# Attention bias products issued between the value-key sums, and each step's first up products issued ahead of the attention products, on TensorE

## The chip, the cores and the metric

The kernel runs on one core of one Trainium2 chip. The metric is the device time of one execution in microseconds (us), and the number to predict is the median of several runs. Matrix work runs on TensorE (PE; its weight loads are listed as PEld), element-wise work on VectorE (DVE), ScalarE (ACT) and GpSimd (POOL), and SyncE (SP) issues loads. Each engine works through its own instructions in the order in which they were written, and waits on semaphores that other engines count up.

## The reference

The input x is 8 x 1024 tokens of 128 numbers in float32. Three blocks are applied one after the other, each on a layer norm of x and each added to x:

```python
x = x + 0.5 * ffn(layernorm(x))
x = x + attention(layernorm(x))
x = x + 0.5 * ffn(layernorm(x))
```

`ffn` is a mixture of 16 experts of width 176, of which each token uses its best two, plus one shared expert of width 352 that all tokens use: `silu(x @ sw1 + sb1) * (x @ sw3 + sb3) @ sw2 + sb2`. `attention` is linear attention with 16 heads of 8 features:

```python
q, k, v = (split(x @ W + b) for W, b in ((Wq, bq), (Wk, bk), (Wv, bv)))
q, k = elu(q) + 1, elu(k) + 1
kv = einsum('bhnd,bhnf->bhdf', k, v)        # one 128x128 matrix, block diagonal, per batch row
out = einsum('bhnd,bhdf->bhnf', q, kv)
return out.reshape(b, n, d) @ Wp + bp
```

## The kernel before

The program is five stages with barriers between them: `front(0)` (first layer norm, routing and shared expert), `experts(0)`, `front(1)` (attention, then second layer norm, routing and shared expert), `experts(1)` and `combine`. The change is in `front(1)`, which takes the stretch from about 419 to 706 us of the profiled span.

`front(1)` treats the eight batch rows as groups of 1024 tokens. A group is two chunks of 512 tokens, and a chunk is four tiles of 128. Each engine has its order of work written out by hand; a step `step_1(s)` works on several groups at once: the attention of group a = s + 1, the gate of group s, and the shared expert of group s - 1. In front of the steps stands `opening()`, with the attentions of groups 0 and 1 and no shared expert yet. The step s = 1 treats group 2 in the order of the opening, and its shared expert follows the gate; the steps s = 2 to 6 treat groups 3 to 7 with `between` = None; from s = 7 on there is no attention.

The attention of a group on TensorE (`attention`, near L1270) issues:

- `queries(a, 0)` and `(a, 1)` (L1224), `keys(a, 0)` to `(a, 3)` (L1236): features from the transposed rows. ACT takes exp and copies v, and DVE finishes the feature map (`phi_k`, L622, counts `kvmr`).
- `values_keys(a, 0)` to `(a, 3)` (L1246): sums of v by k in the bank `p_b`. Each waits for its `phi_k`.
- `project(a)` (L1252): after `heads_only` on DVE (L630) has cut the sum down to the heads' blocks, the product with Wp. ACT copies it to `kvp` (`projected`, L1010, counts `kvpr`).
- `attend(a, 0)` and `(a, 1)` (L1256 to L1266): for each chunk one bias product of ones by bp, 128x512 (L1259), which opens the accumulation in bank `p_r[2 + h]`, and then eight recorded products of `phq` by `kvp` (L1264) into the same bank. DVE adds the result to x (`attended`, L636, counts `x3r`).

The shared expert follows in units m = 6 (s - 1) + i, i = 0 to 5. `ups(m)` (L1154) is two groups of three 512-column products into the banks `p_hg`, which are the same four banks as `p_r`. Unit i = 0 uses banks 0 and 1, and waits for `kvmr` (the keys in those banks have been read) and for `lo`, from the step before. Unit i = 1 uses banks 2 and 3 and waits for `x3r`: both attention products have been read by DVE. ACT makes silu of the first group (L946), and DVE multiplies (`gates(m)`, L561). `downs(m - 2)` (L1168) is eight recorded products; it waits for `gates(m - 2)`. In a step with i = 0, `count(s)` (L1118, L1121) comes behind `downs`. It waits for the expert mask of the group, which DVE makes in `hot(s)` (L499, L504).

DVE's order in the steps s = 2 to 6 around the attention is: `heads_only`, `indices(s)`, `attended(a, 0)`, `attended(a, 1)`, `hot(s)`, `gates(m)`, `moments` (L429), `gates(m + 1)`, `variances`, `outs` of the chunk before (L571), `sums`, `places` (L509 to L532), `gates(m + 2)`, `shifts`, `residual` (L579, L583), `gates(m + 3)`, `moments_a` (L591), `gates(m + 4)`, `outs` of this chunk (L571), and more. On TensorE `downs(m + 3)` waits for that last `outs`. ACT's order is `projected`, `exps(s)`, a table load, `silus(m)`, with four row scalings around it.

`places(s)` gives POOL the slots for the sends of the group's rows (16 indirect DMAs a group), and `rewrite` on DVE waits for the first half of them to land.

Of the kernel before, what the change touches and what calls it, by code (L numbers as in the profile page):

```python
# [75 lines left out]
def wait(eng, sem, value):  # L76

    if not (isinstance(value, int) and value <= 0):
        eng.wait_ge(sem, value)
# [60 lines left out]
def front(nc, k, sb, ps, n, xa, xs, w=None, ys=None):  # L140

    with phase(nc) as sem, ExitStack() as ctx:
# [96 lines left out]
        with nc.Block(no_gpsimd_drain=True) as block:  # L239
# [861 lines left out]
            def _(pe):  # L1101
                def gating_mm(g):
                    if g == 0 and n == 0:
                        pe.wait_ge(gate_in, 32)
                    pe.wait_ge(xtr, place_of["gate", 2 * g + 1] + 1)
                    wait(pe, based, g)
                    for i in range(GT):
                        last = pe.matmul(p_g[:, i * E:(i + 1) * E],
                                         xt[(2 * g + i // CHUNK) % 4][:, i % CHUNK * P:
                                                                      (i % CHUNK + 1) * P],  # L1110
                                         k.gw[:], start=True, stop=True)
                    last.then_inc(gate, 1)
# [23 lines left out]
                def ups(m):  # L1136
                    c, f = divmod(m, 3)
                    if not 0 <= c < CHUNKS:
                        return
                    o, wd = FEAT[f]  # L1140
                    if f == 0:
                        pe.wait_ge(lo, c + 1)
                    for g in range(2):
                        user, a = 2 * m + g - NH, m // 6 + 2
                        if n == 0 or m % 6 > 1 or a >= GROUPS:
                            wait(pe, (silu, aa)[user % 2], user // 2 + 1)
                        elif m % 6 == 0:
                            pe.wait_ge(kvmr, 4 * a + 3 + g)
                        else:
                            pe.wait_ge(x3r, 2 * a + 1 + g)  # L1150
                        cols = slice(g * SH + o, g * SH + o + wd)
                        parts = ((k.sw13h, xth), (k.sw13h, xtl), (k.sw13l, xth))
                        for q, (w_, x_) in enumerate(parts):
                            last = pe.matmul(p_hg[(2 * m + g) % NH][0:wd], w_[:, cols],  # L1154
                                             x_[c % NX][:], start=q == 0, stop=q == 2)
                        last.then_inc((up_h, up)[g], 1)

                def downs(m):
                    c, f = divmod(m, 3)
                    if not 0 <= c < CHUNKS:  # L1160
                        return
                    wd = 97 if f == 2 else P
                    pe.wait_ge(aa, m + 1)
                    if f == 0:
                        wait(pe, outr, c - NZ + 1)
                    for q in range(CHUNK):
                        tok = slice(q * P, (q + 1) * P)
                        last = pe.matmul(p_z[c % NZ][:, tok], gated[c % 2][0:wd, f, tok],  # L1168
                                         k.sw2[0:wd, f], start=f == 0 and q == 0, stop=f == 2,
                                         skip_group_check=True)  # L1170
                    last.then_inc(down, 1)
# [46 lines left out]
                def queries(g, h):  # L1218
                    pe.wait_ge(xtr, place_of["attention", 2 * g + h] + 1)
                    if g >= 3:  # L1220
                        pe.wait_ge((silu, aa)[h], 6 * (g - 3) + 5)
                    else:
                        wait(pe, kvmr, 4 * (g - 1) + 3 + h)
                    pe.matmul(p_r[h][:], k.wqkv[:, 0:D], xt_a[h][:], start=True, stop=True  # L1224
                              ).then_inc(qmm, 1)

                def keys(g, r):
                    if r >= 2:
                        pe.wait_ge(qmr, 2 * g + r - 1)
                    elif g >= 3:  # L1230
                        pe.wait_ge((silu, aa)[r], 6 * (g - 3) + 6)
                    else:
                        wait(pe, x3r, 2 * (g - 1) + r + 1)
                    for i in range(2):
                        q = (2 * r + i) % CHUNK
                        last = pe.matmul(p_r[(2 + r) % 4][:, i * 2 * D:(i + 1) * 2 * D],  # L1236
                                         xt_a[r // 2][:, q * P:(q + 1) * P], k.wqkv[:, D:3 * D],
                                         start=True, stop=True)
                    last.then_inc(kvmm, 1)

                def values_keys(g, r):
                    pe.wait_ge(kvmr, 4 * g + r + 1)
                    if r == 0:
                        wait(pe, kvpr, g)
                    for i in range(2):
                        last = pe.matmul(p_b[:, 0:D], v[r % 2][:, i], phk[r % 2][:, i],  # L1246
                                         start=r == 0 and i == 0, stop=r == 3 and i == 1)
                    last.then_inc(vtkr, 1)

                def project(g):  # L1250
                    pe.wait_ge(kvtr, g + 1)
                    pe.matmul(p_b[:, D:2 * D], kvt[:], k.wp[:], start=True, stop=True  # L1252
                              ).then_inc(kvpmm, 1)

                def attend(g, h):
                    pe.wait_ge(kvmr, 4 * g + 1 + h)  # L1256
                    pe.wait_ge(kvpr, g + 1)
                    pe.wait_ge(qmr, 2 * g + h + 1)
                    pe.matmul(p_r[2 + h][:], k.onesr[:],  # L1259
                              k.bp[:].unsqueeze(1).to_broadcast([P, CHUNK, D]), start=True,  # L1260
                              stop=False, skip_group_check=True)
                    for i in range(CHUNK):
                        tok = slice(i * P, (i + 1) * P)
                        last = pe.matmul(p_r[2 + h][:, tok], phq[h][:, tok], kvp[:], start=False,  # L1264
                                         stop=True, skip_group_check=True)
                    last.then_inc(omm, 1)  # L1266

                def attention(a, between=None, c=0):
                    queries(a, 0)
                    queries(a, 1)  # L1270
                    keys(a, 0)
                    keys(a, 1)
                    if between is None:
                        gating_mm(a - 1)
                    values_keys(a, 0)
                    keys(a, 2)
                    values_keys(a, 1)
                    keys(a, 3)
                    if between is not None:
                        between(c)  # L1280
                    values_keys(a, 2)
                    values_keys(a, 3)
                    project(a)
                    if between is not None:
                        between(c + 1)
                    attend(a, 0)
                    attend(a, 1)

# [10 lines left out]
                def step_1(s):  # L1299
                    a, f = s + 1, s + 1  # L1300
                    turning, attending, gating = (g < GROUPS for g in (s + 2, a, s))
                    if s == 1:
                        attention(a, turn, 2)
                        gating_mm(s)
                    elif attending:
                        attention(a)
                    elif gating:
                        gating_mm(s)
                    for i in range(6):
                        m = 6 * (s - 1) + i  # L1310
                        ups(m)
                        downs(m - 2)
                        if i == (1 if s == 1 else 0) and gating:
                            count(s)
                        if i in (1, 2) and turning:
                            turn_a(2 * (s + 2) + i - 1)
                        if i == 4 and s == GROUPS - 1:
                            table()
                        if i == 4:
                            turn(2 * f)  # L1320
                        if i == 5:
                            turn(2 * f + 1)
# [278 lines left out]
```

## Time and profile before

| | |
|---|---|
| median of 3 runs | 945.28 us (945.28 to 947.96) |
| profiled execution | 946.02 us, of which the recorded span is 944.3 us |
| mean granted TensorE clock over the span | 0.941 of full speed |
| busy in the span | PE 788.2 us (83%), DVE 581.1 (62%), POOL 567.7 (60%), ACT 469.5 (50%) |
| the bias products, L1259 | 16, 468 to 775 ns each |
| the attention products, L1264 | 128 records, 270 to 422 ns each |

The profile is one execution. A row of the timeline gives the start in us, the busy time of the merged instructions, the engine, the line, what is written and read, and how many records were merged. In brackets stands how long the engine sat idle just before and who released it. Ends of matmuls are modelled, and neighbouring matmuls overlap; the distance between two starts is the safer number. `f_phg` in the rows is the set of four banks `p_hg` and `p_r`; `f_pb` is `p_b`.

### The profile page before, as it was taken

Reading aid. Unit: us, or ns where it says so; the run is one execution under the profiler, and the core shown is the slowest. Engines: PE = TensorE matmul, PEld = TensorE weight load, DVE = VectorE, ACT = ScalarE, POOL = GpSimd, SP = SyncE. Lnnn points to the kernel's source line nnn. Section 1 sums busy time; section 2 is a strip of 40 time slices with the busy share of each in tenths; the row PEclk is TensorE's granted clock in tenths of the full one; section 3 lists DMA queues with packets and bytes.
Section 4 is the critical chain, followed back from the end, with each engine's and each line's share of the span. In section 5 each row is a group of like instructions: output and inputs, shape, how many; then the busy total and the mean of one; then the engine's idle time right before and its main releaser. Section 6 shows DMA issues by size and latency. Waiting matters only on the chain. (4 is left out here: it accounts for less than half of the span.)

```text
span 944.3 us, 20435 instructions
## 1 busy us (share of the span) xinstructions
PE 788.2 (83%) x5348; PEld 703.0 (74%) x5349; DVE 581.1 (62%) x2146; ACT 469.5 (50%) x968; POOL 567.7 (60%) x585
## 2 busy tenths in 40 slices
PE   2899999896999999936678999999878999999910
PEld 2577777676999999924566777788767999999910
DVE  7688786643555555537658877766644555555535
ACT  2455566423555555515457667674424555555500
POOL 1376777772777776751156667654653777776730
PEclk9999999987999999977889999999998999999965
DMA  9921221132333333334112211110133333333349
GB/s 280 155 65 55 69 69 60 53 95 64 104 101 104 101 104 103 97 113 141 51 35 79 60 55 46 32 38 29 47 85 78 102 106 103 102 104 97 91 180 380
DMA packets 83816, 90.45 MB, mean 96 GB/s; under 512 B 20391, under 2 KB 69421, under 8 KB 82733
## 3 DMA queue, kind: packets, MB, share of 16 engines
q1 hardware_dynamic: 64046, 45.41, 19.0%
q0 software_dynamic: 17408, 35.95, 11.3%
q10 hardware_dynamic: 2304, 8.39, 2.2%
q8 instruction: 27, 0.44, 0.2%
q14 instruction: 31, 0.25, 0.1%
HBM read 47.45 MB, written 44.37 MB: 97 GB/s over the span
## 5 line engine op out<-in xcount | busy, mean ns | idle before, releaser
L1408 POOL DMA_INDIRECT ys<-e_y,e_x x288 | 275.8, 958 | 134.0 <-issue 86.8
L354 POOL DMA_INDIRECT xs<-f_xrow,f_slot x256 | 260.7, 1018 | 130.0 <-issue 74.1
L1527 PE MATMUL e_py<-w,e_at 97*128 (+1 forms) x1152 | 152.1, 274 | 0.0
L1527 PEld LDWEIGHTS e_py<-w,e_at 97*128 97x128 f32 (+1 forms) x1152 | 139.9, 191 | 0.1
L1432 DVE TENSOR_TENSOR e_a<-e_pu,e_sil 128x352 f32<-128x352 f32 x144 | 75.6, 525 | 97.5 <-ACT e_sil L1458 97.5
L1439 DVE TENSOR_SCALAR e_y<-e_py,e_x 128x128 f32<-128x128 f32 x288 | 87.8, 347 | 57.7 <-PE e_py L1527 57.4
L1168 PEld LDWEIGHTS f_pz<-sw,f_gated 128*128 128x128 f32 (+1 forms) x768 | 100.8, 193 | 15.3 <-DVE f_gated L561 5.2
L1458 ACT ACTIVATE e_sil<-e_pu 128x352 f32<-128x352 f32 x144 | 66.9, 464 | 90.3 <-PE e_pu L1504 90.3
L1502 PE MATMUL e_pu<-w13h,e_xth 128*128 x288 | 107.2, 372 | 0.0
L946 ACT ACTIVATE f_sil<-f_phg,sb 128x512 f32<-128x512 f32 (+1 forms) x96 | 65.1, 685 | 83.1 <-PE f_phg L1154 77.7
L1168 PE MATMUL f_pz<-sw,f_gated 128*128 128x128 f32 (+1 forms) x768 | 102.2, 277 | 3.7 <-DVE xa L571 3.6
L1452 ACT ACTIVATE e_xth<-e_px 128x256 fp32r<-128x256 f32 x144 | 55.4, 385 | 98.9 <-PE e_px L1491 98.9
L561 DVE SCALAR_TENSOR_TENSOR f_gated<-f_phg,sb,f_sil 128x512 f32<-128x512 f32 (+1 forms) x96 | 71.5, 746 | 44.3 <-ACT f_sil L946 36.8
L1154 PE MATMUL f_phg<-f_xth,sw13h 128*128 128x512 f32 (+1 forms) x192 | 88.3, 460 | 7.9 <-ACT f_sil L946 6.3
L1503 PE MATMUL e_pu<-w13l,e_xth 128*128 x288 | 94.1, 327 | 0.0
L1504 PE MATMUL e_pu<-w13h,e_xtl 128*128 x288 | 94.1, 327 | 0.0
L1464 ACT ACTIVATE e_at<-e_pa 96x512 f32<-96x512 f32 x144 | 85.6, 594 | 1.6 <-PE e_pa L1514 1.6
L1514 PE MATMUL e_pa<-ident,e_a 128*96 128x128 f32 x576 | 86.2, 272 | 0.0
L1154 PE MATMUL f_phg<-f_xtl,sw13h 128*128 128x512 f32 (+1 forms) x192 | 77.4, 403 | 0.0
L1154 PE MATMUL f_phg<-f_xth,sw13l 128*128 128x512 f32 (+1 forms) x192 | 77.2, 402 | 0.0
L1491 PE MATMUL e_px<-ident,e_x 128*128 128x128 f32 x288 | 57.7, 282 | 19.0 <-DMA e_x<-xs 15.1
L1514 PEld LDWEIGHTS e_pa<-ident,e_a 128*96 128x96 f32 x576 | 67.2, 125 | 5.1
(168 smaller groups left out, 1328.3 us busy)
## 6 DMA issues: line engine op xcount, KB each, us to landing
e_x<-xs SPq DMA_DIRECT2D x288, 65.0 KB
f_yt<-ys SPq DMA_DIRECT2D x16, 512.0 KB, 4.1
c_yt<-ys SPq DMA_DIRECT2D x8, 1024.0 KB, 10.1
ys<-e_y,e_x POOLq DMA_INDIRECT x288
xa<-in_attn_x ACTq DMA_DIRECT2D x8, 512.0 KB, 10.0
xs<-f_xrow,f_slot POOLq DMA_INDIRECT x256, 2.4
out<-xa ACTq DMA_DIRECT2D x8, 512.0 KB
f_raw<-in_ffn_w SPq DMA_DIRECT2D x32, 88.0 KB
```

The source lines that it names most:

```text
L354: pool.indirect_dma_start(xs, bass.IndirectOffsetOnAxis(slot[:, q, i:i + 1], 0), xrow[:, i, :], None).then_inc(done, 16)
L1154: last = pe.matmul(p_hg[(2 * m + g) % NH][0:wd], w_[:, cols], x_[c % NX][:], start=q == 0, stop=q == 2)
L1168: last = pe.matmul(p_z[c % NZ][:, tok], gated[c % 2][0:wd, f, tok], k.sw2[0:wd, f], start=f == 0 and q == 0, stop=f == 2, skip_group_check ...
L1408: pool.indirect_dma_start(ys, bass.IndirectOffsetOnAxis(xin[r][:, t, D:D + 1].bitcast(I32), 0), y[r][:, t, :], None).then_inc(sent[r], 16)
L1432: dve.tensor_tensor(a[r][:], p_u[r][:, :, INTER:UP], sil[r][:], ALU.mult).then_inc(aa, 1)
L1439: last = dve.tensor_scalar(y[s][:, t], p_y[j % 2][:, t * D:(t + 1) * D], xin[s][:, t, D + 1:D + 2], None, ALU.mult)
L1464: act.activation(at[r][0:A0], p_a[0:A0], ACT.Copy).then_inc(turned, 1)
L1502: pe.matmul(o, xth[r][:, tok], k.w13h[:, cols], start=True, stop=False)
L1503: pe.matmul(o, xth[r][:, tok], k.w13l[:, cols], start=False, stop=False)
L1504: last = pe.matmul(o, xtl[r][:, tok], k.w13h[:, cols], start=False, stop=True)
L1514: last = pe.transpose(p_a[0:A0, q * P:(q + 1) * P], a[r][:, t, o:o + A0], k.ident[:])
L1527: last = pe.matmul(p_y[r][:, t * D:(t + 1) * D], at[r][0:rows_, q], w2, start=c == 0, stop=c == 1, skip_group_check=True)
```

## The change

`attend` is split. `bias_of(g, h)` holds its first wait and the bias product, and `attend` keeps the waits for `kvpr` and `qmr` and the products by `kvp`. `attention` calls `bias_of(a, 0)` between `values_keys(a, 2)` and `values_keys(a, 3)`, and `bias_of(a, 1)` behind `values_keys(a, 3)`, for all eight groups. In the steps s = 2 to 6 it also calls `ups(6 (a - 2))`, which is `ups(6 (s - 1))`, behind `project(a)` and ahead of the two `attend`; `step_1` leaves that call out of its loop there. No other engine's order is touched, and no instruction is added or taken away.

```diff
-                def attend(g, h):
+                def bias_of(g, h):
                     pe.wait_ge(kvmr, 4 * g + 1 + h)
-                    pe.wait_ge(kvpr, g + 1)
-                    pe.wait_ge(qmr, 2 * g + h + 1)
                     pe.matmul(p_r[2 + h][:], k.onesr[:],
                               k.bp[:].unsqueeze(1).to_broadcast([P, CHUNK, D]), start=True,
                               stop=False, skip_group_check=True)
+
+                def attend(g, h):
+                    pe.wait_ge(kvpr, g + 1)
+                    pe.wait_ge(qmr, 2 * g + h + 1)
                     for i in range(CHUNK):
...
                     values_keys(a, 2)
+                    bias_of(a, 0)
                     values_keys(a, 3)
+                    bias_of(a, 1)
                     project(a)
                     if between is not None:
                         between(c + 1)
+                    else:
+                        ups(6 * (a - 2))
                     attend(a, 0)
                     attend(a, 1)
...
                         m = 6 * (s - 1) + i
-                        ups(m)
+                        if i > 0 or s == 1 or not attending:
+                            ups(m)
                         downs(m - 2)
```

## Rows read from the trace of the kernel before

**Rows 1.** Windows: busy us and records per engine, granted clock, DMA share, GB/s.

```profile
500.00:640.00 140.00, 131.63 (x831) 109.92 (x832) 107.48 (x460) 96.42 (x204) 95.40 (x88) 1.00 0.17 53
```

**Rows 2.** Timeline of PE, attention of group 5, step s = 4.

```profile
583.01 0.71 PE L1246 MATMUL f_pb<-f_phk,f_v 128*128 128x128 f32 x4 [0.60 <-DVE f_phk L622]
584.11 0.49 PE L1252 MATMUL f_pb<-wp_s,f_kvt 128*128 128x128 f32 x2 [0.39 <-DVE f_kvt L630]
585.01 0.47 PE L1259 MATMUL f_phg<-bp_s,onesr 128*128 128x512 f32 x1 [0.41 <-issue]
585.32 1.05 PE L1264 MATMUL f_phg<-f_kvp,f_phq 128*128 128x128 f32 x8
586.13 0.48 PE L1259 MATMUL f_phg<-bp_s,onesr 128*128 128x512 f32 x1
...
587.25 0.48 PE L1154 MATMUL f_phg<-f_xth,sw13h 128*128 128x512 f32 x1
...
588.73 1.05 PE L1168 MATMUL f_pz<-sw,f_gated 128*128 128x128 f32 x8
589.62 0.22 PE L1118 MATMUL f_pg<-f_mask,tri 128*128 128x128 bf16 x1
...
589.96 0.48 PE L1154 MATMUL f_phg<-f_xth,sw13h 128*128 128x512 f32 x1
```

**Rows 3.** Timeline of ACT, same step.

```profile
584.64 0.28 ACT L1010 ACTIVATE f_kvp<-f_pb 128x128 f32<-128x128 f32 x1 [2.13 <-PE f_pb L1252]
...
588.23 0.69 ACT L946 ACTIVATE f_sil<-f_phg,sb 128x512 f32<-128x512 f32 x1 [0.19 <-PE f_phg L1154]
```

**Rows 4.** Timeline of DVE, same step.

```profile
587.54 0.69 DVE L636 TENSOR_TENSOR xa<-f_phg,xa 128x512 f32<-128x512 f32 x1 [0.43 <-PE f_phg L1264]
...
588.66 0.23 DVE L504 TENSOR_TENSOR f_mask<-f_onehot 128x128 bf16<-128x128 bf16 x1
588.99 0.75 DVE L561 SCALAR_TENSOR_TENSOR f_gated<-f_phg,sb,f_sil 128x512 f32<-128x512 f32 x1
589.66 1.63 DVE L429 BATCH_NORM_STATS2 f_st<-xa 128x6 f32<-128x128 f32 x8
591.70 0.75 DVE L561 SCALAR_TENSOR_TENSOR f_gated<-f_phg,sb,f_sil 128x512 f32<-128x512 f32 x1 [0.41 <-ACT f_sil L946]
...
599.28 1.63 DVE L591 BATCH_NORM_STATS2 f_sta<-xa 128x6 f32<-128x128 f32 x8
600.83 0.73 DVE L561 SCALAR_TENSOR_TENSOR f_gated<-f_phg,sb,f_sil 128x512 f32<-128x512 f32 x1
601.48 0.67 DVE L571 SCALAR_TENSOR_TENSOR xa<-f_pz,xa 128x512 f32<-128x512 f32 x1
```

**Rows 5.** Timeline of PE, end of the same step.

```profile
602.30 1.13 PE L1168 MATMUL f_pz<-sw,f_gated 128*128 128x128 f32 x8 [0.23 <-DVE xa L571]
```

**Rows 6.** Timeline of DVE, attentions of groups 0, 1 and 2.

```profile
447.81 1.27 DVE L636 TENSOR_TENSOR xa<-f_phg,xa 128x512 f32<-128x512 f32 x2
...
465.76 0.69 DVE L636 TENSOR_TENSOR xa<-f_phg,xa 128x512 f32<-128x512 f32 x1 [1.07 <-PE f_phg L1264]
...
491.74 0.69 DVE L636 TENSOR_TENSOR xa<-f_phg,xa 128x512 f32<-128x512 f32 x1 [3.70 <-PE f_phg L1264]
```

**Rows 7.** Timeline of PE, group 2: value-key sums 2 and 3, first bias.

```profile
486.55 1.16 PE L1246 MATMUL f_pb<-f_phk,f_v 128*128 128x128 f32 x8 [1.69 <-DVE f_phk L622]
...
489.40 0.78 PE L1259 MATMUL f_phg<-bp_s,onesr 128*128 128x512 f32 x1
489.97 1.73 PE L1264 MATMUL f_phg<-f_kvp,f_phq 128*128 128x128 f32 x8
```

**Rows 8.** Timeline of PE, attention of group 7, step s = 6.

```profile
644.54 0.47 PE L1259 MATMUL f_phg<-bp_s,onesr 128*128 128x512 f32 x1 [0.41 <-issue]
...
648.40 0.48 PE L1154 MATMUL f_phg<-f_xth,sw13h 128*128 128x512 f32 x1
```

**Rows 9.** Timeline of DVE, behind the gate of the last group.

```profile
692.95 0.17 DVE L542 SCALAR_TENSOR_TENSOR f_xrow<-f_rec,f_wtop 128x4 f32<-128x4 f32 x1 [5.11 <-DMA xs<-f_xrow,f_slot]
```

## The prediction

> **What bounds the kernel now.** I read the page's slices first (TensorE busy in nine tenths of most slices, and the change lies in the second front stage), then the windows of that stage, then the timelines of one step engine by engine. In the stretch of the full steps TensorE is busy 131.63 of 140 us at the full 2.4 GHz (granted clock 1.00) [rows 1]. That alone doesn't make it the bound, since five steps of about 30 us each repeat the same few stalls, and the question is which engine closes the loop.
>
> In the attention of group 5 TensorE stands still three times: 0.60 us before the last value-key sum (it waits for DVE), 0.39 before `project` (DVE again), and 0.41 before the first bias product [rows 2]. The last is labelled "issue", but ACT finishes `kvp` at 584.64 + 0.28 = 584.92 [rows 3], and the bias starts at 585.01, 0.09 later: it is the wait for `kvpr`, which stands ahead of the bias although the bias doesn't need it. I use 0.09 as the time from an end to the start that it releases.
>
> Behind the attention the loop runs through DVE. `gates(m + 1)` starts at 591.70 after an idle 0.41, released by ACT's silu, which comes from `ups(m + 1)` of 589.96 on TensorE. From there to `outs` at 601.48 no row of DVE has an idle time; the rows at 600.83 and 601.48 are the last of that chain [rows 4]. `downs(m + 3)` waits for this `outs` (0.23 idle) and starts at 602.30 [rows 5]. TensorE has little to spare in between: its units follow each other without a gap. So TensorE's front half of a step and DVE's back half make the period, and they meet at `gates(m + 1)`. What the change is worth in a step is how much earlier that one instruction starts.
>
> **The bias products, part one.** Between two neighbours on TensorE a bias product costs 585.32 - 585.01 = 0.31 us [rows 2]. `bias_of(a, 0)` fits into the 0.60 and `bias_of(a, 1)` into the 0.39; their wait for `kvmr` is one that a value-key sum ahead of them has passed already, so nothing new waits. The cover is DVE's `phi_k` and `heads_only`. If the cover were gone each would cost its 0.31 there and save it later, which is zero. The banks differ from `p_b`, so the running sum isn't touched.
>
> For the openings the cover and the end differ by group:
> - Group 0: both bias products are covered, but the first `attended` on DVE (447.81, two merged, no idle) isn't released by TensorE; DVE is late by itself [rows 6]. I count 0. It could be as much as 0.62 if the next queries were awaited, but DVE's norms stand between.
> - Group 1: DVE idles 1.07 for the product [rows 6]. Two times 0.31 = 0.62 goes straight to it, and statistics, gate and routing follow on DVE.
> - Group 2: DVE idles 3.70 for it [rows 6]. Here the value-key sums 2 and 3 run as one row of eight records [rows 7], so `bias_of(a, 0)` stands uncovered and costs 0.31. The first bias product was at half clock: 489.97 - 489.40 = 0.57, its row busy 0.78 against 0.47 [rows 2, 7]. With the second at 0.31 the saving is 0.57 + 0.31 - 0.31 = 0.57. If the clock stays low over different work, it is 0.31.
>
> Sum of the openings: 0.62 + 0.57 = 1.19 us, with bounds 0.9 and 1.8.
>
> **The up products, part two.** Work it from `project`, which starts at 584.11 and isn't moved. Let the first up product start x later. Then:
> - six up products: 588.73 - 587.25 = 1.48;
> - the first attention product without its bias: 586.13 - 585.32 = 0.81;
> - from the first record of the second attention product (586.13 + 0.31 = 586.44) to DVE's second `attended` at 587.54: 1.10 [rows 2, 4].
>
> That `attended` starts at 584.11 + x + 3.39. The mask starts 588.66 - 587.54 = 1.12 behind it and takes 0.23 [rows 4]. Now comes the new stall. TensorE has only `downs` (589.62 - 588.73 = 0.89) between the attention and `count`, where before it also had the six up products. `count` waits for the mask: 0.09 for the release, 0.34 from `count` to `ups(m + 1)` (589.96 - 589.62), 1.74 from there to `gates(m + 1)` (591.70 - 589.96) [rows 2, 4]. Together 584.11 + x + 3.39 + 1.35 + 0.09 + 0.34 + 1.74 = 591.02 + x, against 591.70. The step gains 0.68 - x.
>
> DVE's own order gives nearly the same: from the second `attended` 1.12 to the mask, at most 0.33 to `gates(m)`, 0.67 to the moments, and 1.55 for these (600.83 - 599.28, the same eight statistics), 3.67 in all, or 591.17 + x [rows 4]. Today's 0.33 holds a wait for silu, which ends at 588.92; ACT stood idle 0.19 before it [rows 3], so that silu comes earlier once its up product does. I take the path over `count`.
>
> For x the trace has no row. Both waits of `ups` (`lo`, and the `kvmr` that the value-key sums have passed) are long satisfied. A follower on TensorE starts about 0.24 before the modelled end of the row ahead (586.13 against 585.32 + 1.05 = 586.37); `project` ends at 584.60, so x is at least 0.25 [rows 2]. At most it is 0.90, the start of today's bias. I take 0.40, near the low end, since the rows show no cost of a satisfied wait in a running queue and here some of it is exposed. So 0.68 - 0.40 = 0.28 a step. The ends are +0.43 and -0.22 (-0.37 if DVE's order decides).
>
> So of the 1.40 us of idle time, and of two bias products and six up products that find a place in it, most comes back as a bubble: `downs` ends at 584.51 + 1.48 + 1.62 + 0.89 = 588.50 and `count` starts at 584.51 + 3.39 + 1.35 + 0.09 = 589.34, 0.84 of nothing. The 0.28 then passes through DVE's unbroken chain to `outs` and to the next step. Step 6 starts from the same places; its half-clock stretch (below) I leave as it is. Five steps: 1.40 us.
>
> **Through to the end.** The last group's rows are sent behind its slots, and DVE then waits 5.11 us for a send to land before it can finish the stage [rows 9]. Slots come from `places`, behind `gates(m + 1)`, so the gain passes. Nothing of SP's or POOL's order moves.
>
> Sum: 1.19 + 1.40 = 2.59 us. The profiled execution goes from 946.02 to 943.4. It lies 0.74 above the median of the runs, and the same difference puts the median at 945.28 - 2.59 = 942.7.
>
> **Rivals.**
> - *The steps give nothing.* Both waits and weight load are exposed behind `project`, x is 0.7 or DVE's order decides; the openings alone stay: 945.28 - 1.19 = 944.1. For it: the two paths to `gates(m + 1)` are within 0.15. Against: x of 0.7 is more than the row of `project` itself.
> - *The half-clock stretch of step 6 goes.* From the first bias to the first up product this step took 648.40 - 644.54 = 3.86 us, where step 4 took 587.25 - 585.01 = 2.24 [rows 2, 8]: 1.62 us for a drop to 1.2 GHz behind the three closely spaced stalls. The change fills them. Then 942.7 - 1.6 = 941.1. Against: the stretch may come again at another place.
> - *Slower: the clock falls in the new bubble.* The 0.84 before `count` is longer than any stall of rows 2, and where the clock falls behind it a step pays about 1.62. Two falls (3.24) eat the whole gain, four make 945.28 - 2.59 + 6.48 = 949.2. For it: step 6 shows that stalls of 0.4 to 0.6 can be enough. Against: the idle time of a step falls in total, and steps 2 to 5 kept 1.00 with 1.40 of it in a row [rows 1, 2].
>
> The Trainium skill, "TensorE: Matmul & The Clock Gate", section "A second HAM failure mode: psum-queue depth-cycling", says that frequent small idles between groups of matmuls alone can make the clock swing between its levels; by that rule the third rival is the one to fear. The trace bears it out for one step in five.
>
> **How the numbers follow.** Forecast as worked out: 0.50. Steps give nothing: 0.20. Step 6 freed: 0.22. Slower: 0.08. A measurement of this kernel tells about 0.3%, 2.8 us, from no change, so "faster" begins below 942.4, just under my forecast. Of the forecast's 0.50 I put 0.20 beyond it (x of 0.25 alone adds 0.75), and with step 6 freed faster has 0.42. The same: 0.30 + 0.20 = 0.50. Slower: 0.08. The range goes from 940.0 (step 6 freed and x at its low end: 941.1 - 0.75, and some more) to 945.4 (x near 0.9 in the steps: 945.28 - 1.19 + 1.1).
>
> **What would show it.** Right: the bias rows between the value-key sums with no shift of `project`; the first up product about 0.40 behind `project`; an idle of about 0.8 before `count`, released by the mask; `gates(m + 1)` 0.3 earlier counted from `project`; a period of 29.7 us. Wrong: no idle before `count` (then a step gains about 1 us, and the whole 6), a second `attended` more than 0.7 later than now counted from `project`, or new windows with a granted clock under 1.00 between 500 and 640 us.

## The result, and the profile after

The changed kernel takes 942.67 us (median of 19 runs, 937.44 to 946.15); the kernel before, run beside it, takes 946.99 (19 runs, 943.49 to 950.33). The ratio is 0.9954 with a 95% interval of 0.9940 to 0.9967: 4.4 us faster, between 3.1 and 5.7. The forecast was a gain of 2.59 and a time of 942.7. That the time agrees to the tenth is luck: the gain is 1.8 us larger than forecast, and before took 1.7 us more in this comparison than the 945.28 from which the forecast was counted. The profiled execution took 942.32 us (span 940.6) against 946.02 (span 944.3), at a mean granted clock of 0.940 against 0.941.

First the windows of the changed kernel: the stretch of [rows 1], the first 5 us of group 2's attention, and the first 5 us behind `project` in steps 2 to 6 (columns as in [rows 1]).

```profile
500.00:640.00 140.00, 133.30 (x845) 111.11 (x844) 105.84 (x463) 95.49 (x201) 96.05 (x89) 1.00 0.17 54
487.17:492.17 5.00, 5.00 (x41) 4.74 (x42) 1.68 (x3) 0.88 (x2) 3.78 (x5) 1.00 0.18 57
521.34:526.34 5.00, 4.55 (x32) 4.10 (x32) 3.52 (x25) 4.45 (x11) 3.84 (x4) 1.00 0.16 53
550.96:555.96 5.00, 4.56 (x32) 4.11 (x32) 3.52 (x25) 4.44 (x11) 3.84 (x4) 1.00 0.18 57
580.59:585.59 5.00, 4.56 (x32) 4.10 (x32) 3.55 (x25) 4.45 (x11) 3.84 (x4) 1.00 0.16 53
610.23:615.23 5.00, 4.56 (x32) 4.10 (x32) 3.54 (x25) 4.45 (x11) 3.84 (x4) 1.00 0.17 53
639.39:644.39 5.00, 4.56 (x32) 4.11 (x32) 3.51 (x25) 2.55 (x5) 2.15 (x3) 1.00 0.12 40
```

The full clock is granted in all five attentions, step 6 too, where before the clock fell [rows 8]. The starts of `project` lie 29.62 to 29.64 us apart in the first four rows of steps (30.00 before), and 29.16 from the fourth to the fifth (29.53 before).

TensorE in the attention of group 5, the answer to [rows 2] and [rows 5]. The bias is now line 1257, and both attention products stand in one row of 16 records.

```profile
578.65 0.48 PE L1257 MATMUL f_phg<-bp_s,onesr 128*128 128x512 f32 x1
579.50 0.71 PE L1246 MATMUL f_pb<-f_phk,f_v 128*128 128x128 f32 x4 [0.36 <-DVE f_phk L622]
579.96 0.47 PE L1257 MATMUL f_phg<-bp_s,onesr 128*128 128x512 f32 x1
580.59 0.49 PE L1252 MATMUL f_pb<-wp_s,f_kvt 128*128 128x128 f32 x2 [0.15 <-DVE f_kvt L630]
580.83 0.48 PE L1154 MATMUL f_phg<-f_xth,sw13h 128*128 128x512 f32 x1
582.31 1.95 PE L1266 MATMUL f_phg<-f_kvp,f_phq 128*128 128x128 f32 x16
584.09 1.06 PE L1168 MATMUL f_pz<-sw,f_gated 128*128 128x128 f32 x8
585.70 0.23 PE L1118 MATMUL f_pg<-f_mask,tri 128*128 128x128 bf16 x1 [0.55 <-DVE f_mask L504]
586.06 0.48 PE L1154 MATMUL f_phg<-f_xth,sw13h 128*128 128x512 f32 x1
598.42 1.13 PE L1168 MATMUL f_pz<-sw,f_gated 128*128 128x128 f32 x8 [0.23 <-DVE xa L571]
```

The idle of 0.60 ahead of the last value-key sum has become 0.36, the 0.39 ahead of `project` 0.15, and the 0.41 behind it is filled. A new idle of 0.55 stands before `count`, released by the mask. The wait of `downs(m + 3)` for `outs` is as it was, 0.23.

DVE in the same step, the answer to [rows 4]:

```profile
584.29 0.69 DVE L636 TENSOR_TENSOR xa<-f_phg,xa 128x512 f32<-128x512 f32 x1 [0.20 <-PE f_phg L1266]
585.42 0.23 DVE L504 TENSOR_TENSOR f_mask<-f_onehot 128x128 bf16<-128x128 bf16 x1
585.57 0.74 DVE L561 SCALAR_TENSOR_TENSOR f_gated<-f_phg,sb,f_sil 128x512 f32<-128x512 f32 x1
586.23 1.64 DVE L429 BATCH_NORM_STATS2 f_st<-xa 128x6 f32<-128x128 f32 x8
587.81 0.75 DVE L561 SCALAR_TENSOR_TENSOR f_gated<-f_phg,sb,f_sil 128x512 f32<-128x512 f32 x1
688.60 0.17 DVE L542 SCALAR_TENSOR_TENSOR f_xrow<-f_rec,f_wtop 128x4 f32<-128x4 f32 x1 [5.62 <-DMA xs<-f_xrow,f_slot]
```

Counted from `project`, `gates(m + 1)` starts at 587.81 - 580.59 = 7.22 instead of 591.70 - 584.11 = 7.59 [rows 2, 4]: 0.37 earlier, and now without an idle time. The last row answers to [rows 9]: the wait for the last sends is still there, 5.62 instead of 5.11.

### The profile page after: what moved, and what is told of

Same layout as the page of the kernel before. It is cut to its first block and busy times, and to the rows that moved or that the text cites. A ratio compares the mean times of both kernels' runs of the same rounds, so it can differ in the third digit from the quotient of the medians.

```text
span 940.6 us, 20435 instructions
## 1 busy us (share of the span) xinstructions
PE 785.1 (83%) x5348; PEld 699.7 (74%) x5349; DVE 580.3 (62%) x2146; ACT 470.5 (50%) x968; POOL 568.9 (60%) x585
## 6 DMA issues: line engine op xcount, KB each, us to landing
c_yt<-ys SPq DMA_DIRECT2D x8, 1024.0 KB, 10.4
```

## The experiments

For each, where a step's work starts behind `project` (us; steps with no disturbance, all alike within 0.05; worked out from the starts of the rows), the period of the steps, and from `project` of group 2 to that of group 3 (here and below, "period" is the time from one `project` to the next). Each ratio and its interval are those on record for runs taken beside each other; they are not the quotient of the two medians. The comparisons differ in the time of before (medians 946.45 for e1 to e4, 953.76 for e5, e7 and e8, 948.84 for f1), so times in us from different comparisons are not to be set against each other:

| kernel | 2nd `attended` | mask | `gates(m)` | `gates(m+1)` | period | group 2 to 3 |
|---|---|---|---|---|---|---|
| before | 3.43 | 4.55 | 4.88 | 7.59 | 30.00 | 35.99 |
| changed | 3.70 | 4.83 | 4.98 | 7.22 | 29.63 | 34.17 |
| bias only | 2.94 | 4.07 | 4.67 | 7.12 | 29.54 | 34.16 |
| ups only | 4.17 | 5.29 | 5.44 | 7.68 | 30.09 | 36.02 |
| late count | 3.70 | 4.83 | 4.98 | 7.18 | 29.57 | 35.86 |
| half ups | 3.01 | 4.15 | 4.67 | 6.88 | 29.28 | 34.16 |
| bias only + late count | 2.95 | 4.07 | 4.67 | 6.88 | 29.28 | 34.17 |
| half ups + ACT order | 3.01 | 4.18 | 4.32 | 6.57 | 28.97 | 34.18 |

The last column holds the clock as well. At 35.99 and 36.02 a half-clock stretch lies over group 2's attention; at 35.86 it lies 23.7 us behind `project` of group 2; in the other rows it lies 10.2 to 10.4 us behind it. No profile is without one in this place, so what the last kind costs isn't known.

**e1_bias_only: the bias move alone.** Against the changed kernel:

```
-                    else:
-                        ups(6 * (a - 2))
...
-                        if i > 0 or s == 1 or not attending:
-                            ups(m)
+                        ups(m)
```

> The bias products stand between the value-key sums as in the changed kernel, but all six up products stay behind the attention products. Theory A (the two parts work against each other: the bias move gives all of the gain, and the up products ahead hold back the attention products and with them DVE's second attended and the mask): the second attended starts 2.9 us behind project (before 3.43, changed 3.70), no idle before count, gates(m + 1) 7.13 behind project (before 7.59, changed 7.22), so a step of about 29.5 us against 30.0 before and 29.63 changed; whole kernel 3.5 us under before and equal to or up to 0.5 under the changed one. Rival B (the up products in the hole are what gains): a step of 29.9 us or more, kernel only 1.2 to 2 us under before.

Measured: 941.04 us, ratio 0.9932 (0.9911 to 0.9952). TensorE behind `project` (581.83):

```profile
582.69 2.05 PE L1266 MATMUL f_phg<-f_kvp,f_phq 128*128 128x128 f32 x16 [0.37 <-ACT f_kvp L1010]
586.86 0.22 PE L1118 MATMUL f_pg<-f_mask,tri 128*128 128x128 bf16 x1
```

The wait for `kvp` is open again (0.37) and `count` waits for nothing. Yet the steps are shorter than with both parts. The bias move alone is the whole gain of a step, and 0.09 more.

**e2_ups_only: the up products alone.** Against the changed kernel:

```
 def attend(g, h):
...
+    bias_of(g, h)
...
-                    bias_of(a, 0)
...
-                    bias_of(a, 1)
```

> The up products stand ahead of the attention products in steps 2 to 6, but each bias product stays directly ahead of its attention products. Theory A: the second attended comes 4.3 us behind project, an idle of about 0.8 before count, released by the mask, gates(m + 1) 7.8 behind project, a step of 30.2 us, kernel 1 us slower than before (ratio 1.001, not to be told from 1). Rival B: a step of 29.6 to 29.7 us and the kernel 2 us under before.

Measured: 945.12 us, ratio 0.9980 (0.9964 to 0.9995). TensorE, then DVE (`project` at 582.96):

```profile
588.53 0.23 PE L1118 MATMUL f_pg<-f_mask,tri 128*128 128x128 bf16 x1 [0.55 <-DVE f_mask L504]
```

```profile
587.12 0.69 DVE L636 TENSOR_TENSOR xa<-f_phg,xa 128x512 f32<-128x512 f32 x1 [0.43 <-PE f_phg L1267]
```

The `attended` comes 4.17 behind `project` instead of 3.43, the stall before `count` is there, and a step is 0.09 longer. The two parts add up: the ups ahead cost 0.09 with or without the bias move (29.63 - 29.54; 30.09 - 30.00), and the bias move gives 0.46 with or without them. The steps came as theory A had them, within 0.15 us; the whole kernel did not, since it is 0.2% faster than before with longer steps. That is the first sign of something that the step's sum doesn't hold.

**e3_half_ups: only the first three up products ahead.** Against the changed kernel:

```
-                def ups(m):
+                def ups(m, halves=(0, 1)):
...
-                    for g in range(2):
+                    for g in halves:
...
-                        ups(6 * (a - 2))
+                        ups(6 * (a - 2), (0,))
...
-                        if i > 0 or s == 1 or not attending:
-                            ups(m)
+                        ups(m, (1,) if i == 0 and s > 1 and attending else (0, 1))
```

> As the changed kernel, but only the first three of the six up products stand ahead of the attention products, which fills the 0.66 us between the earliest start behind project (0.24) and the landing of kvp (0.90) and no more. Theory A: second attended 3.0 behind project, idle before count under 0.1, but ACT's silu can't start before 3.96 behind project (kvp copy, exps, a row scaling and the table load stand ahead of it), so gates(m) comes at 4.7 and gates(m + 1) at 6.95: a step of 29.35 us, kernel 1.4 us under the changed one. If ACT doesn't bind, 6.53 and 28.95 us. Rival B: more of the six products behind the hole makes a step longer than 29.63.

Measured: 938.46 us, ratio 0.9908 (0.9883 to 0.9933). TensorE, then ACT (`project` at 580.63):

```profile
580.87 0.47 PE L1154 MATMUL f_phg<-f_xth,sw13h 128*128 128x512 f32 x1
581.65 1.95 PE L1266 MATMUL f_phg<-f_kvp,f_phq 128*128 128x128 f32 x16
585.07 0.23 PE L1118 MATMUL f_pg<-f_mask,tri 128*128 128x128 bf16 x1
```

```profile
583.28 1.28 ACT L946 ACT_TABLE_LOAD   x1
584.58 0.69 ACT L946 ACTIVATE f_sil<-f_phg,sb 128x512 f32<-128x512 f32 x1
```

Three products last 581.65 - 580.87 = 0.78 us and cover the wait for `kvp`. The attention products start 1.02 behind `project` instead of 1.72 (582.31 - 580.59), the mask comes 0.68 earlier and `count` has no wait. Now ACT binds: its silu for `gates(m)` starts right behind a table load of 1.28, and e7 below shows it by moving that silu. Its median is the lowest of the four versions of its comparison (e1 to e4).

**e4_late_count: `count` behind the second up products.** Against the changed kernel:

```
+                        late = s > 1 and attending
+                        if i == 1 and late:
+                            count(s)
                         downs(m - 2)
-                        if i == (1 if s == 1 else 0) and gating:
+                        if i == (1 if s == 1 else 0) and gating and not late:
```

> As the changed kernel, but in steps 2 to 6 count stands behind the six products of ups(m + 1), so that its wait for the mask no longer holds TensorE. Theory A (DVE's own order from the second attended is as long as the path over count): the idle before count goes, ups(m + 1) starts 0.9 us earlier against project, and gates(m + 1) stays at 7.2 behind project; a step stays at 29.6 us, kernel within 0.5 us of the changed one. Rival C (the new stall before count is what limits the gain, as the prediction's sum took it): gates(m + 1) at 6.4 to 6.7 and a step of 28.8 to 29.1 us, kernel 3 us under the changed one.

Measured: 941.80 us, ratio 0.9936 (0.9917 to 0.9955); TensorE (`project` at 583.53), then DVE:

```profile
587.85 0.48 PE L1154 MATMUL f_phg<-f_xth,sw13h 128*128 128x512 f32 x1
589.33 0.23 PE L1118 MATMUL f_pg<-f_mask,tri 128*128 128x128 bf16 x1
```

```profile
587.24 0.69 DVE L636 TENSOR_TENSOR xa<-f_phg,xa 128x512 f32<-128x512 f32 x1 [0.20 <-PE f_phg L1266]
590.72 0.73 DVE L561 SCALAR_TENSOR_TENSOR f_gated<-f_phg,sb,f_sil 128x512 f32<-128x512 f32 x1
```

The up products come 4.32 behind `project` instead of 5.47, the stall is gone, and the period falls by 0.06 only. From the second `attended` to `gates(m + 1)` DVE needs 590.72 - 587.24 = 3.48 us of its own work, and that was the other path all along. In the changed kernel both paths end within 0.1 us of each other (7.22 with the wait for the mask, 7.18 without). From group 2 to 3 this kernel took 35.86, although its bias products are moved: a half-clock stretch at 512.2 to 515.6 us lies there.

**e5_bias_late_count: e1 and e4 together.** 

> The bias products moved, all six up products behind the attention products, and count behind ups(m + 1) in steps 2 to 6. With the bias move alone, TensorE's path over count sets gates(m + 1) at 7.12 behind project, and this takes count's 0.34 out of it. Theory (three paths meet at gates(m + 1): TensorE 6.79, DVE's order 6.5, ACT's silu behind its table load 6.95, of which the last decides): gates(m) at 4.67 as before, gates(m + 1) at 6.9, a step of 29.3 us. Rival (ACT doesn't bind): 6.8 and 29.2 us or less.

Measured: 942.83 us, ratio 0.9902 (0.9875 to 0.9928; before took 953.76 in this comparison). DVE, `project` at 580.21:

```profile
584.88 0.75 DVE L561 SCALAR_TENSOR_TENSOR f_gated<-f_phg,sb,f_sil 128x512 f32<-128x512 f32 x1 [0.37 <-ACT f_sil L946]
587.10 0.73 DVE L561 SCALAR_TENSOR_TENSOR f_gated<-f_phg,sb,f_sil 128x512 f32<-128x512 f32 x1
```

The same 6.88 and 29.28 as with half the ups, by another way: with `attended` early, ACT's silu sets the step (an idle of 0.37 for it).

**e7_half_ups_act: e3, and on ACT the first silu ahead of the rows.** Against e3:

```
-                    if turning:
+                    if s == 1:
...
-                    silus(m)
-                    if turning:
...
-                    silus(m + 1)
+                        silus(m + 1)
+                    else:
+                        silus(m)
+                        if turning:
+                            rows_a(2 * (s + 2))
+                        silus(m + 1)
+                        if turning:
+                            rows_a(2 * (s + 2) + 1)
```

> As the kernel with three up products ahead of the attention products (step 29.28 us), and on ACT in the steps from 2 on the first silu stands ahead of the two row scalings instead of between them. Theory (there ACT's silu at 3.95 behind project holds gates(m) at 4.67): silu at 2.4, gates(m) at 4.3 right behind the mask, gates(m + 1) at 6.53, as the last of these steps shows already where there is no row scaling; a step of 28.9 us and a kernel 1.5 us faster than that one. Rival: the row scalings come later and hold the transposes on TensorE or turned rows on ACT; a step of 29.3 us or more.

Measured: 942.65 us, ratio 0.9885 (0.9859 to 0.9911). ACT, then DVE (`project` at 585.03):

```profile
587.44 0.69 ACT L946 ACTIVATE f_sil<-f_phg,sb 128x512 f32<-128x512 f32 x1
```

```profile
589.35 0.74 DVE L561 SCALAR_TENSOR_TENSOR f_gated<-f_phg,sb,f_sil 128x512 f32<-128x512 f32 x1
591.60 0.75 DVE L561 SCALAR_TENSOR_TENSOR f_gated<-f_phg,sb,f_sil 128x512 f32<-128x512 f32 x1
```

The silu starts 2.41 behind `project` instead of 3.95, no gate waits for it, and a step takes 28.97, as the theory had it. In the whole kernel the further gain isn't shown: the ratio to before is 1.15% under 1, but its interval overlaps with that of e3 (0.9883 to 0.9933), and its 942.65 us are those of the changed kernel, in a comparison in which before took 953.76.

**e8_openings_only: the bias moved for groups 0 to 2 alone.** The core of the edit, against the changed kernel (and `ups` put back as in e1):

```
+                    if g > 2:
+                        bias_of(g, h)
...
+                    if between is not None:
+                        bias_of(a, 0)
```

> The bias products are moved in groups 0 to 2 alone; steps 2 to 6 are those of the kernel before. Theory: steps of 30.0 us; from project of group 2 to project of group 3 34.2 us, as in the changed kernel (before 36.0), of which 0.9 us are work and 0.9 a half-clock stretch that no longer lies over the attention; kernel 2.0 us faster than before. Rival (the forecast's own sum): 35.1 us there and a kernel 1.2 us faster.

Measured: 949.92 us, ratio 0.9985 (0.9962 to 1.0009); from group 2 to 3 it took 35.85, not 34.2, and the 2.0 us didn't come. That miss has a row to it: the half-clock stretch had moved from the attention to 510.7 to 514.1 us, as in e4. Three of the five later attentions lost clock too:

```profile
522.82:527.82 5.00, 4.63 (x21) 4.30 (x22) 2.29 (x21) 3.39 (x8) 3.59 (x4) 0.66 0.16 53
554.42:559.42 5.00, 4.63 (x30) 4.08 (x31) 3.69 (x25) 4.28 (x10) 3.84 (x4) 1.00 0.17 57
584.42:589.42 5.00, 4.63 (x21) 4.30 (x22) 2.26 (x20) 3.39 (x8) 3.84 (x4) 0.66 0.16 53
616.05:621.05 5.00, 4.63 (x30) 4.09 (x31) 3.72 (x25) 4.28 (x10) 3.84 (x4) 1.00 0.17 53
645.56:650.56 5.00, 4.63 (x21) 4.23 (x22) 2.42 (x21) 1.86 (x4) 2.15 (x3) 0.67 0.12 40
```

For the openings it is inconclusive. But it asks how often the old order loses the clock, and the next runs answer that.

**f1_filler: the kernel before with two useless bias products between the value-key sums of steps 2 to 6.** Their banks are started anew by the real ones. Against before (`bias_of` as in the change):

```
 def attend(g, h):
     pe.wait_ge(kvpr, g + 1)
     pe.wait_ge(qmr, 2 * g + h + 1)
+    bias_of(g, h)
...
+                    if between is None:
+                        bias_of(a, 0)
                     values_keys(a, 3)
+                    if between is None:
+                        bias_of(a, 1)
```

> The order of the kernel before, and in steps 2 to 6 two bias products more, in the places to which the change moves them; the ones ahead of the attention products stay and start the banks anew, so the added ones are work for nothing that only fills the stalls. Theory D (the half-clock stretches over the attention of steps 2 to 6, 5 in 15 such steps of the old order and none in 30 of the orders with the bias products between the sums, come from the idle time that the bias products fill): steps stay at 30.0 us, none of the five is a step of 31.6, and the kernel is 1.5 to 2.7 us faster than before although it does more. Rival E (where the stretches fall is chance, or depends on the step's length): stretches come as in the kernel before, and the ratio is 1.000 or above.

Measured: 946.02 us (12 runs) against 948.84, ratio 0.9978 (0.9965 to 0.9991). More work, and 2.1 us faster. Its attentions:

```profile
523.16:528.16 5.00, 4.63 (x30) 4.09 (x31) 3.77 (x25) 4.28 (x10) 3.83 (x4) 1.00 0.16 53
583.13:588.13 5.00, 4.63 (x30) 4.09 (x31) 3.70 (x25) 4.27 (x10) 3.83 (x4) 1.00 0.16 53
642.65:647.65 5.00, 4.63 (x30) 4.09 (x31) 3.71 (x25) 2.54 (x5) 2.10 (x3) 1.00 0.12 40
```

The first, third and fifth are shown; the other two are at 1.00 as well. The periods are 29.98 to 30.00, and 29.52 for the last, as before: the fillers saved no work, and the clock is what is left to explain the gain. The runs' own records go the same way: over the whole span the mean granted clock was 0.938 in the 12 runs with the filler and 0.934 in the 17 of before beside them. They don't say where in the span it was gained.

**f2_filler_again, c1_before_again, c3_before_third, c2_after_again: the same kernels, profiled once more.**

> The kernel with the added bias products once more, for the count of steps: again five of 30.0 us by theory D, one or two of 31.6 by rival E.

> The kernel before once more, for its profile. If the half-clock stretch over group 2's attention (488.0 to 491.4 us in the profile before) belongs to the old order of work there, it stands there again; if it falls where it likes, it is gone or elsewhere. The step stays at 30.0 us, and the stretch in step 6 (645.0 to 648.4) may or may not return.

> The kernel before a third time. Theory D: of its five steps one or two are 1.6 us longer than 30.0. Rival E: none, as chance would also allow.

> The changed kernel once more, for its profile. Theory D: five steps of 29.63 us, none lengthened by a half-clock stretch over its attention; project of group 2 to project of group 3 34.2 us. Rival E: one of the five about 1.6 us longer, as in two profiles of the kernel before.

Call an attention low when the 5 us behind its `project` have a granted clock under 1.00. Measured: the filler again (948.35 us) has no low attention in five; before again has one, in group 4 (945.31 us), and the third time one, in group 7 (945.74 us):

```profile
551.71:556.71 5.00, 4.58 (x21) 4.24 (x22) 2.26 (x20) 3.39 (x8) 3.85 (x4) 0.66 0.16 53
```

```profile
643.12:648.12 5.00, 4.58 (x21) 4.28 (x22) 2.26 (x20) 1.85 (x4) 2.12 (x3) 0.66 0.12 40
```

The changed kernel again (942.86 us) has none. One of its steps took 29.98 and not 29.63, with the full clock throughout; DVE waited longer there for a send (in the first profile 1.96 at this place), which is the likely cause:

```profile
544.79 0.17 DVE L542 SCALAR_TENSOR_TENSOR f_xrow<-f_rec,f_wtop 128x4 f32<-128x4 f32 x1 [2.59 <-DMA xs<-f_xrow,f_slot]
```

Counted over all profiles, for steps 2 to 6: with the old order (before three times, openings only) the clock fell in 6 of 20 attentions. Each fall began 0.9 to 1.7 us behind `project`; in the three that have another step behind them the period is 31.60 to 31.63 instead of 30.00. With the filler the clock fell in 0 of 10, with the bias moved (seven profiles) in 0 of 35, with the ups only in 0 of 5. At 6 in 20, ten attentions in a row escape by chance about once in 35 times, so the filler's ten alone are thin; the 45 in which the first two stalls are shortened are not. Each profile of before had exactly one, about 1.6 us an execution. The filler's 2.1 (0.9 to 3.3) agrees with it.

The gain of the filler rests on its 12 timed runs. Its two profiles don't show it: the second front stage, from DVE's first sum (L579) to the first expert product, took 287.4 and 289.9 us in them and 287.5 to 288.7 in those of before. Part of the reason stands in group 2, where the filler changes nothing. The rows are windows, first of before, then before again, then the filler again:

```profile
488.10:493.10 5.00, 5.00 (x29) 4.86 (x29) 0.93 (x2) 0.88 (x2) 3.78 (x5) 0.67 0.18 57
487.07:492.07 5.00, 5.00 (x41) 4.73 (x41) 1.38 (x2) 0.87 (x2) 3.78 (x5) 1.00 0.19 57
486.30:491.30 5.00, 5.00 (x29) 4.81 (x29) 0.86 (x2) 0.88 (x2) 3.78 (x5) 0.66 0.18 56
510.60:514.00 3.40, 3.40 (x13) 2.94 (x14) 2.03 (x11) 0.56 (x2) 2.70 (x3) 0.50 0.38 141
```

The filler again has two half-clock stretches between the groups 2 and 3 and took 37.71 us there. Counted over all profiles, the attention of group 2 is low in 5 of 6 with the bias in its old place in the opening (before three times, filler twice, ups only) and in 0 of 8 with the bias moved there. But in those eight the stretch isn't gone, it lies later: in six 10.2 to 10.4 us behind `project`, in two (e4, e8) 23.7 us behind it, and these two pay 1.7 us for it (35.86 and 35.85 against 34.17).

## Why the prediction was right, and where it was short

**Where the gain sits.** The stretch from `gates(m + 1)` to `outs` ran through DVE as said: 0.37 earlier at the gate is 0.37 less in the period, and `downs(m + 3)` still waits 0.23. Five steps give 1.85 us instead of 1.40. The bias move, costed at zero in its new place, was indeed hidden in the idles for `phi_k` and `heads_only`.

**x.** I took 0.40; it is 580.83 - 580.59 = 0.24, the low end of 0.25. A satisfied wait costs nothing that can be seen here. That adds 0.16 to the step. Of it 0.07 goes again: the second `attended` starts 584.29 - 582.31 = 1.98 behind the first attention product, where I had 0.81 + 1.10 = 1.91. I had used 0.81 for a group of eight records, which is the distance where a bias or up product follows; from the first attention product to `downs` the two groups took 584.09 - 582.31 = 1.78, or 0.89 each. From `attended` to `gates(m + 1)` it took 587.81 - 584.29 = 3.52, as in my sum. So 0.28 + 0.16 - 0.07 = 0.37, and the step is closed.

**The bubble.** Predicted 0.84, with 0.89 from start to start for `downs`; by the same reckoning it measured 0.72 (584.09 + 0.89 = 584.98 to 585.70). The profile, which goes by the modelled end, says 0.55. It is released by the mask. Where my text treats it as the price of the change, the runs correct it: taking the bubble out (e4) gives 0.06, since DVE's order behind `attended` is as long. I had worked out that order's length, 0.15 from the path over `count`, but took it for a second reckoning of the same end; it is a path of its own, which stays when the bubble goes.

**Credit to the wrong part.** I reckoned both edits of a step as one sum, 0.68 - x, under the heading of the up products, and so did not see that the ups ahead of the attention products lose. They fill a wait of 0.41 with 1.48 us of work, and `attended` pays for the rest. Half of them fits (e3), and from there ACT's silu is the bound.

**The openings.** Forecast 1.19. Group 1 to 2 took 24.43 and 24.46 instead of 24.64 to 24.68, 0.2 where I had 0.62, and even that isn't firm: e4 and e8, with the same openings, took 24.73 and 24.69. Group 2 to 3 took 34.17 where before again took 34.64; both have a half-clock stretch there, 10 to 11 us behind `project` (497.5 to 500.9 and 498.0 to 501.4). That is 0.47 where I had 0.57. So 0.5 to 0.7 is work. Where the rest of group 1's 0.62 went I did not test. With the steps' 1.85 the work comes to 2.3 to 2.6; that this is near my 2.59 is luck, since the steps gave more than I had and the openings less.

**The clock.** It was my second rival, at 0.22, and it is the term that I left out of the sum. Behind the stall triple 0.60, 0.39, 0.41 TensorE's clock fell from 2.4 to 1.2 GHz in 6 of 20 steps; with the first two shortened it did in none of 45. I read it as one step's accident that may come again elsewhere. In three profiles of before it came once each time, and over group 2's attention it came in two of three: there it costs 35.99 - 34.64 = 1.35 more than the stretch 11 us behind `project` that the third has in its place. The Trainium skill, "TensorE: Matmul & The Clock Gate", section "A second HAM failure mode: psum-queue depth-cycling", says that frequent small idles can do this. The filler kernel is the test, and agrees: 0 low attentions in 10, and 0.22% less time. Why three such stalls drop the clock in one step and not in the next, and which of them is needed, stays open. The slower rival, that the new bubble drops the clock, fell: 1.00 in all ten attentions of the changed kernel's two profiles.

**The sum.** 1.85 + 0.5 to 0.7 + 1.6 to 2.1 = 4.0 to 4.7, against 4.4 measured (3.1 to 5.7). It isn't closed: group 2's stretch would add up to 1.35, but it is moved and not gone, and in e4 and e8 it cost 1.7 at its new place. From `project` of group 0 to that of group 7 the changed kernel took 195.24 and 195.58 us, before 198.80, 198.06 and 198.80, 3.1 less. The stage from DVE's first sum to the first expert product took 284.5 us (two profiles) against 288.25 (three), 3.8 less, and the spans differ by 3.1. Behind the attentions some is given back: the first profile of the changed kernel has a long half-clock stretch at 661.4 to 671.6, where that of before has a short one at 672.3 to 675.7. Over the whole span the mean granted clock is not higher after the change (0.940 and 0.932 in its two profiles, 0.941, 0.939 and 0.941 in the three of before), since stretches elsewhere come and go; that clock is won is shown at the attentions alone. How much of group 2's stretch stays in the total is open. The upper end of my range, 945.4, is 0.2 above what stands behind it (945.28 - 1.19 + 1.1 = 945.2), which changes nothing.

## What to carry to other kernels

Size the work that is moved into a wait by the wait: against the bias move alone, three products in a wait of 0.4 us gave 0.26 a step (29.54 to 29.28), six cost 0.09. Before crediting a reorder, follow what is delayed (here the sum another engine adds) as carefully as what is filled, and work out each edit alone. Look at the granted clock stretch by stretch over several executions: in this kernel short stalls in a row had a price of their own, in some executions of a step and not in others.

## What was not expected of the hardware

Useless matrix products made the kernel faster by 0.22% (0.09 to 0.35%). They put 0.31 us of work into each of two stalls of 0.60 and 0.39 us, and 6 low attentions in 20 became 0 in 10. From the value-key sums of such an attention on, no idle of TensorE is longer than 0.60, yet it falls to half clock for some 3.4 us. The changed kernel's stall of 0.55, with only 0.36 and 0.15 in the 7 us ahead of it, was followed by no drop in ten attentions.
